# Keys of the first batch by narrow products, the other batches regrouped by direct transfers from two queues

### What is the reference?

```python
def modulated_linear(x, s, aff_w, aff_b, w, b):
    style = s @ aff_w.T + aff_b
    w_mod = w[None, :, :] * style[:, None, :]
    demod = rsqrt(sum(w_mod * w_mod, axis=2) + EPS)
    return einsum('bni,boi->bno', x, w_mod * demod[:, :, None]) + b

kx = modulated_linear(x, s, k_aff_w, k_aff_b, k_w, k_b).reshape(B, N, 16, 32)
scores = einsum('bnhd,bnjd->bnhj', kx, kx) / sqrt(32)      # 16 x 16 among the heads of one token
out = einsum('bnhj,bnjd->bnhd', softmax(scores), kx).reshape(B, N, 512)
x = x + modulated_linear(out, s, o_aff_w, o_aff_b, o_w, o_b)
```

### What does the change do?

The keys of batch 0 are no longer built from split operands. ScalarE scales wk by the style of batch 0, and 256 float32 matmuls of 128x32 by 128x128 write the keys already grouped, in two halves of the contraction; ScalarE evicts the first half into kt, column by column, and VectorE adds the second. The demodulation factors are brought into that grouping by four small matmuls. The other three batches keep the split products, but their results go from ks (batch 2: oc) to kt_in directly, 8 transfers from SyncE's queue and 8 from GpSimd's, without the scratch in HBM. Putting the heads together moves from VectorE to GpSimd and is done for three batches; the diagonal copies of the first round come by transfer too. Adding the bias of O to x moves from GpSimd to ScalarE, except for the last batch. One item less is projected ahead of the rounds, and the attention of a round stands at another place in it. The style of K is loaded and computed in two halves, loads of x for batches 2 and 3 wait for the first keys, and all squares of wk are GpSimd's. The regrouping of the last batch is spread over more queues. The core of the diff:

```diff
+FILLS = [[8, 9], [10, 11], [12, 13], [14, 15], [16, 17], [18, 19], [20, 21], [22, 23]]
+AFTER = FILLS[-1][-1] + 1
+SPLITS = {3: ("o", 0), 5: ("o", 1), 7: ("o", 2)}
+HEADS = {0: [4, 5, 6, 7], 2: [8, 9], 3: [10, 11], 4: [12, 13], 5: [14, 15]}
+BIASES = {3: 0, 4: 1, 6: 2}
+AV_FIRST = (4, 6)
...
+        def k_rows(b):
+            return oc if b == 2 else ks
+        OF_POOL = REGROUP[4::2]
+        OF_SP = [hg for hg in REGROUP if hg not in OF_POOL]
+        K_SP, K_POOL = REGROUP[0::2], REGROUP[1::2]
+        def kt_dma(eng, b, hh, g):
+            dst = kt_in[32 * g:32 * g + 32, C * hh:C * hh + C, :]
+            return eng.dma_start(dst, k_rows(b)[32 * hh:32 * hh + 32, g, :, :])
...
+            def load_x(b):
+                sp.dma_start(xs[:, b, :, :], x_v[b].rearrange("c p n -> p c n")).then_inc(x_loaded[b], DMA)
+            def regroup_k(b, part):
+                sp.wait_ge(s["proj_out"], C * b)
+                if b > 1:
+                    sp.wait_ge(s["kt_ready"], Q * (b - 1))
+                for hh, g in K_SP[4 * part:4 * part + 4]:
+                    kt_dma(sp, b, hh, g).then_inc(kt_landed[b], DMA)
 
             def diagonal(r):
 
-                sp.wait_ge(s["kt_ready"], 2 * r + 2)
-                sp.wait_ge(s["s_ps"], 2 * r)
+                if r < 2:
+                    sp.wait_ge(s["kt_dve"], C)
+                else:
+                    sp.wait_ge(s["kt_ready"], 2 * r - 2)
+                if r == 0:
+                    sp.wait_ge(s["zeroed"], 1)
+                else:
+                    sp.wait_ge(s["s_ps"], 2 * r)
...
             def regroup_last(half):
 
                 sp.wait_ge(s["ot_ready"], NQ - 2 + 2 * half)
                 if half == 0:
-                    sp.wait_ge(s["split_lo"], C * (2 * B - 1))
-                for hh, g in OF_SP:
+                    sp.wait_ge(s["split_lo"], C * (2 * B - 2))
+                for hh, g in LAST_OF_SP[half]:
                     oc_last_dma(sp, half, hh, g).then_inc(oc_landed[B - 1 + half], DMA)
...
             load()
-            regroup_first()
-            keep_k(1, 0)
-            keep_k(1, 1)
-            regroup_k(1)
+            sp.wait_ge(s["proj_ps"], C)
+            load_x(2)
+            diagonal(0)
+            load_x(3)
             diagonal(1)
-            keep_k(2, 0)
+            for part in range(2):
+                regroup_k(1, part)
             diagonal(2)
-            keep_k(2, 1)
+            regroup_k(2, 0)
             diagonal(3)
-            regroup_k(2)
-            regroup_out(0)
...
+            def first_keys(p, half):
+                bank = bank_of(p) if half == 0 else late_bank(p)
+                for hh in range(HC):
+                    for i in range(2 * half, 2 * half + 2):
+                        if p == 0 and hh == 0:
+                            pe.wait_ge(s["wk_act"], i + 1)
+                            pe.wait_ge(x0_loaded[i], DMA)
+                        for g in range(G):
+                            last = nc.tensor.matmul(bank[32 * g:32 * g + 32, P * hh:P * hh + P],
+                                                    wk_of[:, i, P * p + D * hh:P * p + D * hh + D],
+                                                    xs[:, 0, i, P * g:P * g + P], start=(i % 2 == 0), stop=(i % 2 == 1))
+                last.then_inc(s["half_ps" if half == 0 else "proj_ps"], 1)
 ...
-            def project_first(i):
...
             def scores(q):
 
                 k = q % Q
-                if q < 2:
-                    pe.wait_ge(s["kd_ready"], q + 1)
-                else:
-                    pe.wait_ge(s["kd_landed"], q // 2 * G * DMA)
+                pe.wait_ge(s["kd_landed"], (q // 2 + 1) * G * DMA)
...
+            warm_up(ps_s[:, 1, :], 4)
+            style_k(ps_v[:, 0, :], 0)
+            warm_up(ps_s[:, 1, :], 9)
+            first_keys(0, 0)
+            style_k(ps_v[:, 0, :], 1)
+            first_keys(1, 0)
+            pe.wait_ge(s["factors_k"], 4)
             pe.wait_ge(s["wk_squared"], C)
             partial_rows(ps_v[:, 1, :], C, style_sq[:, 0, :, :], wk_sq)
-            project_first(1)
+            first_keys(2, 0)
             sum_parts(1, C, ex[:, 0, :], ps_s[:, 0, :], "var_k_ps")
-            project_first(2)
-            project_first(3)
-            pe.wait_ge(s["aff_o_loaded"], DMA)
-            partial_rows(ps_v[:, 0, :], SC, cond, aff[:, 1, :, :])
+            first_keys(3, 0)
+            turn_variance(ps_s[:, 1, :])
+            first_keys(0, 1)
+            first_keys(1, 1)
+            first_keys(2, 1)
+            pe.wait_ge(s["factors_k"], 9)
+            first_keys(3, 1)
+            style_o(ps_a[:, 0, :])
             projection(C)
-            sum_parts(2, SC, ex[:, 1, :], ps_s[:, 1, :], "style_o_ps")
             projection(C + 1)
             pe.wait_ge(s["factors_o"], 2)
             pe.wait_ge(s["wo_squared"], C)
-            partial_rows(ps_v[:, 1, :], C, style_sq[:, 1, :, :], wo_sq)
+            partial_rows(ps_a[:, 1, :], C, style_sq[:, 1, :, :], wo_sq)
             projection(C + 2)
-            sum_parts(3, C, ex[:, 0, :], ps_s[:, 0, :], "var_o_ps")
-            pe.wait_ge(s["factors_o"], 3)
+            sum_parts(2, C, rows_o[:, :], ps_a[:, 0, :], "var_o_ps")
             projection(C + 3)
-            projection(2 * C)
 
             for r in range(ROUNDS):
                 scores(2 * r)
                 scores(2 * r + 1)
-                if r > 0:
+                values(2 * r)
+                values(2 * r + 1)
+                if r in AV_FIRST:
                     attention(2 * r - 2)
                     attention(2 * r - 1)
-                values(2 * r)
-                values(2 * r + 1)
-                for p in FILLS[r]:
+                projection(FILLS[r][0])
+                if r > 0 and r not in AV_FIRST:
+                    attention(2 * r - 2)
+                    attention(2 * r - 1)
+                for p in FILLS[r][1:]:
                     projection(p)
...
+            def scale_wk(i):
+                act.wait_ge(wk_loaded[i], DMA)
+                act.wait_ge(s["factors_k"], 1 + i // 2 * 2)
+                nc.scalar.activation(wk_of[:, i, :], wk_t[:, i, :], ACT.Copy,
+                                     scale=style[:, 0, i, 0:1]).then_inc(s["wk_act"], 1)
...
+            def first_keys_out(p):
+                _, b, c, _ = ITEMS[p]
+                act.wait_ge(s["half_ps"], p + 1)
+                for hh in range(HC):
+                    n = place_of(c, hh)
+                    last = nc.scalar.activation(kt[:, :, n], bank_of(p)[:, P * hh:P * hh + P], ACT.Identity,
+                                                bias=consts[:, BIAS_K + n:BIAS_K + n + 1],
+                                                scale=demod_k[:, n, b:b + 1])
+                last.then_inc(s["kt_act"], 1)
...
+            def regroup_last():
+                act.wait_ge(s["ot_ready"], NQ - 2)
+                act.wait_ge(s["split_lo"], C * (2 * B - 2))
+                for hh, g in LAST_OF_ACT:
+                    oc_last_dma(act, 0, hh, g).then_inc(s["oc_act"], DMA)
...
+            def add_bias(b, c):
+                rows = xs[:, b, c, :]
+                if b == 0:
+                    act.wait_ge(s["proj_ps"], C)
+                else:
+                    act.wait_ge(s["split_lo"], C * b)
+                nc.scalar.activation(rows, rows, ACT.Identity,
+                                     bias=consts[:, BIAS_O + c:BIAS_O + c + 1]).then_inc(s["x_biased"], 1)
...
-            def heads_together(q):
...
-            def first_diagonal(q):
...
+            def first_keys_out(p):
+                _, b, c, _ = ITEMS[p]
+                dve.wait_ge(s["proj_ps"], p + 1)
+                dve.wait_ge(s["kt_act"], p + 1)
+                for hh in range(HC):
+                    n = place_of(c, hh)
+                    last = nc.vector.scalar_tensor_tensor(out=kt[:, :, n], in0=late_bank(p)[:, P * hh:P * hh + P],
+                                                          scalar=demod_k[:, n, b:b + 1], in1=kt[:, :, n],
+                                                          op0=ALU.mult, op1=ALU.add)
+                last.then_inc(s["kt_dve"], 1)
...
             for r in range(ROUNDS):
                 q0, q1 = 2 * r, 2 * r + 1
                 maxima(q0)
                 shift(q0)
+                if r - 1 in SPLITS:
+                    if FILLS[r - 1][1] >= FIRST_O:
+                        finish(FILLS[r - 1][1])
+                    for i in range(C):
+                        split_low(*SPLITS[r - 1], i)
                 maxima(q1)
                 shift(q1)
-                if r > 0:
-                    for p in FILLS[r - 1][1:]:
-                        if p >= FIRST_O:
-                            finish(p)
+                if r == 0:
+                    for i in range(2):
+                        split_low("k", B - 1, i)
+                if r > 0 and r - 1 not in SPLITS and FILLS[r - 1][1] >= FIRST_O:
+                    finish(FILLS[r - 1][1])
```

(160 more changed lines are left out.)

373 lines of the change are left out of this document (159 added, 214 removed).

### What did one profiled run look like?

The page is one execution under the profiler, slowest core; times in us unless marked ns, Lnnn a source line. Parts: engine busy times, 40 slices in busy tenths (PEclk is TensorE's granted clock), DMA queues, the critical chain, the costliest instruction groups (busy, mean ns, idle before and its releaser), DMA issues.

```text
span 175.9 us, 4063 instructions; the slowest of 8 cores (171.0 to 175.9 us)
## 1 busy us (share of the span) xinstructions
PE 150.3 (85%) x1598; PEld 123.6 (70%) x1598; DVE 125.0 (71%) x215; ACT 89.4 (51%) x149; POOL 81.7 (46%) x97
## 2 busy tenths in 40 slices
PE   7729999999997399999925998898849997997993
PEld 5527586867885398888815886787637976886892
DVE  0049069535897899997199999999999998416452
ACT  2066468934376807967237927468275659003300
POOL 8062048930008503828906706988108985750000
PEclk9975999999999789999996699999987999999999
DMA  4999991731359632259991569693424711342444
GB/s 54 265 326 318 322 344 69 193 98 67 117 72 225 189 77 46 78 125 183 243 311 28 155 157 218 137 245 109 106 78 112 202 55 61 111 109 52 167 170 174
DMA packets 16547, 27.12 MB, mean 154 GB/s; under 512 B 2768, under 2 KB 6608, under 8 KB 16528
## 3 DMA queue, kind: packets, MB, share of 16 engines
q1 hardware_dynamic: 15376, 24.89, 51.8%
q0 software_dynamic: 1152, 1.97, 4.6%
HBM read 10.60 MB, written 7.34 MB: 102 GB/s over the span
## 4 chain that ended last, share of the span: by engine, by line
issue 22%; PE 21%; DVE 18%; DMA 15%; SPq 12%; POOL 7%; ACT 2%; DVEq 0%; POOLq 0%
DMA kt_in<-k_scratch 7%; SPq L192 7%; DVE kt L696 5%; PE ps_p L363 5%; PE ps_a L363 5%; DVE weights L755 5%; DMA ot<-in_k_w_t 5%; PE ps_p L374 4%; PE ps_a L374 4%; POOL weights L863 4%; POOL xs L900 3%; DVE split L654 3%; SPq L185 2%; DVE xs L778 2%; DMA k_scratch<-ks 2%
## 5 line engine op out<-in xcount | busy, mean ns | idle before, releaser
L363 PE MATMUL ps_p<-split,wo 128*128 128x512 f32 (+1 forms) x168 | 36.8, 376 | 5.4 <-DVE split L654 3.1
L863 POOL TENSOR_TENSOR weights<-ex,inv 128x512 f32<-128x512 f32 x16 | 17.0, 1060 | 49.9 <-issue 33.0
L363 PEld LDWEIGHTS ps_p<-split,wo 128*128 128x128 f32 x168 | 29.2, 195 | 11.7 <-issue 4.1
L363 PE MATMUL ps_p<-split,wk 128*128 128x512 f32 x120 | 29.1, 396 | 0.0
L392 PE MATMUL ps_s<-kd,kt 128*32 128x128 f32 x512 | 18.6, 306 | 10.2 <-DMA kd<-kt 10.2
L546 ACT ACTIVATE pt<-weights 32x512 f32<-32x512 f32 x32 | 20.1, 628 | 11.9 <-DVE weights L755 11.7
L363 PEld LDWEIGHTS ps_p<-split,wk 128*128 128x128 f32 x120 | 22.1, 188 | 5.3 <-ACT ks L520 0.8
L392 PEld LDWEIGHTS ps_s<-kd,kt 128*32 128x32 f32 x512 | 15.8, 124 | 13.7 <-DMA kd<-kt 11.5
L535 ACT ACTIVATE ex<-ex 128x512 f32<-128x512 f32 x16 | 10.1, 631 | 26.6 <-DVE ex L729 26.6
L696 DVE COPY kt<-kt_in 128x512 f32<-128x512 f32 x16 | 14.7, 953 | 6.4 <-DMA kt_in<-k_scratch 6.2
L654 DVE SCALAR_TENSOR_TENSOR split<-oc,style,split 128x512 fp32r<-128x512 f32 (+1 forms) x20 | 13.1, 714 | 8.1 <-ACT split L476 8.1
(11 more groups left out here) (62 smaller groups left out, 219.2 us busy)
## 6 DMA issues: line engine op xcount, KB each, us to landing
out<-xs SPq DMA_DIRECT2D x16, 256.0 KB, 2.5
kd<-kt SPq DMA_DIRECT2D x28, 128.0 KB, 2.9
xs<-in_x SPq DMA_DIRECT2D x3, 1024.0 KB, 18.1
k_scratch<-ks SPq DMA_DIRECT2D x6, 512.0 KB, 3.3
kt_in<-k_scratch SPq DMA_DIRECT2D x12, 256.0 KB, 5.7
oc<-ot SPq DMA_DIRECT2D x30, 64.0 KB, 2.7
oc<-ot POOLq DMA_DIRECT2D x18, 64.0 KB, 2.8
ot<-in_k_w_t SPq DMA_DIRECT2D x4, 256.0 KB, 8.7
```

The lines of the kernel that those rows point to most:

```text
L363: last = nc.tensor.matmul(bank, w[:, a, i, P * c:P * c + P], moving, start=(i == 0 and a == d), stop=(i == C - 1 and a == 1))
L863: nc.gpsimd.tensor_tensor(prob[:, r, :].rearrange("p (n j) -> p n j", j=H), ex[:, r, :].rearrange("p (n j) -> p n j", j=H), inv[:, r, :].u ...
```

### How long did it take before?

| | |
|---|---|
| time, median of 3 runs | 178.57 us (177.42 to 183.22) |
| profiled execution, its own time | 177.66 us |
| its span, slowest core | 175.9 us (cores 171.0 to 175.9) |
| PE busy | 150.3 us, 85% |
| VectorE (DVE) busy | 125.0 us, 71% |
| ScalarE (ACT) busy | 89.4 us, 51% |
| GpSimd (POOL) busy | 81.7 us, 46% |

### What was expected?

PE was taken to set the time wherever its operands are there in time, otherwise waiting for regrouped keys. Opening 3, rounds 7 and tail 1 make 11 us off 178.6 us: about 167 us, between 160.5 and 175.

### Faster or slower?

Faster: a run takes 6.7% less time than it did.

The changed kernel takes 166.89 us (median of 4 runs) against 178.00 us before: a ratio of 0.933, 95% interval 0.921 to 0.945. The prediction was 167 us. Its parts were not right: the opening became longer instead of shorter, and the rounds gained far more than was predicted.

What follows compares the result with a forecast made beforehand.

Steps and rivals of the forecast that it cites:

- the opening: Before the first scores: narrow products take about 8 us, first scores start near 41 us; 3 us gained after moving one item.
- the rounds: Eight attention rounds: direct transfers and GpSimd copies remove most of 10 us of waits for kd; 7 us gained.
- the tail: After the last attention: PE is busy 18.75 of 21 us, so spreading the last transfers gains 1 us at most.
- The danger: GpSimd's copies and transfer issues delay next round's normalisation, 2 us in each of eight rounds: 181 us, chance of slower 0.04.

### Why the time was right and its parts were not

**Main cause.** The kernel became 11 us faster (178.0 to 166.9 us) because PE stopped waiting for the regrouped keys. The scores need a diagonal copy (kd) of the keys; PE's wait for it fell from 8.7 us (mean of six cores whose clock wasn't low at the end) to 0.2 us or less, its whole idle time in the eight rounds of attention from 13.9 to 1.0 us, and the rounds from 99.1 to 86.4 us. Three parts carry this together: with the scratch in HBM put back the kernel took 180.1 us (about 10 us more on the cores whose clock did not fall), with all direct transfers on one queue 178.1 us, with the head copies back on VectorE 172.2 us. They need each other: the direct transfers alone, put into the kernel before, took 173.9 us against 179.0 us, and PE's wait for kd stayed near 8 us on four cores. With scratch and VectorE copies both back it took 180.7 us against 179.1 us before, so the rest of the change, taken together, doesn't pay by itself. What the three parts shorten is one chain: item evicted, keys transferred, heads copied, diagonal copied, scores. From the last eviction of a batch to the first head copy it is 18.2 us by the scratch, directly 11.4 us.

**The time was hit by luck.** The prediction took 3 us for the opening, 7 us for the rounds and 1 us for the tail; 178.6 less these 11 us is 167.6 us. As lengths of the stages, with the one item of 3 us that moves from the opening into the rounds (the opening shrinks by 3 + 3 us, the rounds by 7 - 3 us), this reads:

| stage | predicted | measured, mean of six cores |
|---|---|---|
| opening | 6 us shorter | 1.4 us longer |
| rounds | 4 us shorter | 12.8 us shorter |
| tail | 1 us shorter | 0.5 us shorter |
| sum | 11 us shorter | 11.9 us shorter |

The opening missed by 7.4 us, the rounds by 8.8 us the other way. The two misses nearly cancelled.

**The rounds: right mechanism, too small.** The prediction took 7 us for the rounds from a wait of 10.2 us for kd (that of the slowest core). It left out what a wait costs behind it. In the kernel before the granted clock in the rounds was 0.91 to 0.97 on these cores and after it was 1.00; scores behind a wait took up to 3.64 us where they otherwise take 1.95 us. Because of the clock, on core 4, the same 85.4 us of busy time held one item more. It also left out the smaller waits, 4 us in all on that core, that went with it, such as 2.3 us for VectorE to take a result of O out of its bank. And it said that PE would then bind at about 11 us a round; the rounds took 10.8 us each.

**The opening: the step that failed.** The prediction priced the 256 narrow products of batch 0 at 8 us, by "64 of the scores take 1.95 us", said that the first keys are complete near 26 us, and put the first scores at 41 us. Those 64 are records, and a float32 matmul is two of them: the scores of two quarters are 32 matmuls in the source and 64 records in the trace. The narrow products show 512 records and take 15.2 to 15.9 us, more than the 48 wide products that they replace (11.8 to 14.3 us). On core 4 they end at 30.5 us, and from there to its first scores at 45.7 us it is the 15 us that the prediction had put behind the first keys. Over the six cores the first scores came at 47.4 instead of 46.0 us with an item less done: a loss of about 4 us where a gain of 3 us was forecast.

**But PE's cost alone did not hold the opening.** With half of the narrow products left out the time was 164.7 us, beside 164.75 and 166.43 us of the changed kernel, and the first scores came 0.7 us earlier in the mean of eight cores. The factors wait for a chain through PE (sums, variance, regrouped variance, in order between the narrow products), then ScalarE takes 6 us for 16 evictions, and PE's next products need the banks that these empty. On core 3 of that kernel the evictions ended 4.1 us earlier than on core 3 of the changed one, but PE idled 4.8 us for them and ran the next 40 matmuls at a granted 0.62 instead of 0.81, and its first scores came only 1.5 us earlier. The prediction had no term for these 16 evictions in a row (25.6 to 31.4 us in the changed kernel).

**The tail: right.** 1 us at most was said; it is 0.5 us in the mean (28.5 to 28.0 us), PE being nearly full.

**The danger did not come.** The prediction's way to end slower was GpSimd, late with its own work because of the copies and transfers. It took over the head copies (12.9 us in all) and half of the transfers, but gave away 12 of 16 bias additions, and no core's PE shows a wait for it: in the rounds PE idled 1.0 us in all.

Open: what attention's new place, the moved biases and the spread of the last transfers do one by one was not tried; together with the opening they are worth about minus 1%. The run with the scratch also changed SyncE's order a little, so its 10 us are the route with the order that it needs.

### What carries over to other kernels?

Where an engine waits at intervals for data that another chain regroups, add up that whole chain from the producer's eviction to the consumer's first use, issue time on the queue included: halving the hops, splitting the issue over two queues and giving the copy to an engine with room were each worth 5 to 11 us here while the other two stood, and undoing one brought the wait back. Price a wait with what it costs behind it as well: the scores behind the long waits ran at a lower granted clock. Before pricing a matmul by a group of records, divide the group's count by the matmuls that the source issues. Compare stages over several cores: the core that was slowest before and fastest after showed 16 us where the time fell by 11, and an opening that got shorter where over the cores it got longer.

### What did the runs show of the hardware that was not expected?

- A float32 matmul shows as two records, one float32r matmul as one. 256 float32 matmuls of 128x32 by 128x128 took 15.2 to 15.9 us over the cores, the 48 float32r matmuls of 128x128 by 128x512 that compute the same 11.8 to 14.3 us (granted clock in the opening 0.93 to 1.00).
- A second queue is worth its issue time: 16 transfers of 64 KB took 10.75 us to issue from SyncE and 8 took 5.53 us, while one lands 2 to 3 us after its issue either way. The Trainium skill, page "Trainium Kernel Development and Optimization", section "Key Constraints", says that transfers of several queues run on the same DMA engines and that issuing from several saves only the issue time. This case agrees as far as the landing times go, and the second queue was worth 11 us of the kernel's time (178.1 against 166.9 us).
- Evicting 128 columns with the elements written 64 bytes apart took ScalarE 3.0 us for 8, about 0.38 us each, where 512 columns written in runs took 0.78 us: a quarter of the columns cost half the time. How much of that is the spacing these runs don't show.
- A granted clock of 0.81 can last to the end while PE is full. In the run with the scratch back, cores 7 and 3 both waited over 6 us at round 2; from 82 us on core 7 was granted 0.81 while PE was busy 65.18 of 66.0 us, and core 3 was granted 1.00. Rows by stretch, core 7 and core 3:

```profile
82.00:148.00 66.00, 65.18 (x840) 53.50 (x836) 49.14 (x87) 47.16 (x81) 36.67 (x48) 0.81 0.57 149
```

```profile
82.00:139.00 57.00, 55.35 (x810) 44.46 (x808) 46.93 (x84) 44.31 (x75) 35.34 (x46) 1.00 0.63 167
```

It needs no long wait before it: on core 3 of the changed kernel no wait was longer than 1.2 us, and from 122 us on it was granted 0.81 with PE busy throughout:

```profile
122.00:136.00 14.00, 14.00 (x207) 11.51 (x209) 12.54 (x23) 12.17 (x21) 9.20 (x14) 0.81 0.43 114
```

Why one core keeps or regains the full clock and another does not, these runs don't show.
